# Attention on one core: the order of the row-maximum slots, their waits, and where four projections stand

### What is the reference?

```python
qkv = x @ W_qkv
q, k, v = (to_heads(t) for t in split(qkv, 3))
q, k = apply_rope(q), apply_rope(k)
dots = einsum('bhid,bhjd->bhij', q, k) * 64 ** -0.5
dots = where(causal, -max, dots)
attn = softmax(dots)
out = relu(einsum('bhij,bhjd->bhid', attn, v) @ W_o1) @ W_o2
```

### Which lines change?

All left slots now come ahead of the right ones that follow them: slots 6 to 13 are left 8 to left 15, slots 14 to 19 the right ones. The wait of a slot is split: it waits for a query chunk when it is the first to need it, and for a key chunk when it is the first to need that. A slot n of head 0 stands at step 16 + n, so query chunks 2 and 3 (counted from 0) are first needed at steps 22 and 26, key chunks 2 and 3 at steps 30 and 32; before, both chunks 2 were waited for at step 22, both chunks 3 at step 28. The projections 4 to 7 move from steps 12, 15, 18 and 21 to 13, 17, 20 and 24, and V jobs 0 to 2 from steps 22 to 24 to 21 to 23.

```diff
@@ slots_of_head
     slots = [[whole(0, 0), whole(1, GRP)], [whole(2, 0), whole(3, GRP)]] + [[whole(i, 0)] for i in range(4, SB)]
-    for i in range(SB, SB + GT, 2):
-        slots += [[left(i)], [left(i + 1)], [right(i, 0), right(i + 1, GRP)]]
-    for i in range(SB + GT, QT):
-        slots += [[left(i)], [right(i, 0)]]
-    return slots
+    slots += [[left(i)] for i in range(SB, QT)]
+    slots += [[right(i, 0), right(i + 1, GRP)] for i in range(SB, SB + GT, 2)]
+    return slots + [[right(i, 0)] for i in range(SB + GT, QT)]
+
+
+def chunks_needed():
+
+    queries, keys = [0], [0]
+    for slot in slots_of_head():
+        queries.append(max(queries[-1], max(i // GT + 1 for i, *_ in slot)))
+        keys.append(max(keys[-1], max((first + nb - 1) // GT + 1 for _, _, _, first, nb, _ in slot)))
+    return queries, keys
@@
 SLOTS, PIECES_S = slots_of_head(), pieces_of_head()
+Q_CHUNKS, K_CHUNKS = chunks_needed()
@@
-        9: ("qk", 3, 1), 12: ("qk", 4, 1), 15: ("qk", 5, 1), 16: ("mrow", 1, 0), 18: ("qk", 6, 1), 21: ("qk", 7, 1),
-        22: ("v", 0, 1), 23: ("v", 1, 1), 24: ("v", 2, 1), 25: ("turn", 0, 0), 26: ("out", 0, 0), 27: ("out", 1, 0),
-        28: ("v", 3, 1), 29: ("turn", 1, 0), 30: ("out", 2, 0), 31: ("out", 3, 0), 35: ("turn", 2, 0),
+        9: ("qk", 3, 1), 13: ("qk", 4, 1), 16: ("mrow", 1, 0), 17: ("qk", 5, 1), 20: ("qk", 6, 1),
+        21: ("v", 0, 1), 22: ("v", 1, 1), 23: ("v", 2, 1), 24: ("qk", 7, 1), 25: ("turn", 0, 0), 26: ("out", 0, 0),
+        27: ("out", 1, 0), 28: ("v", 3, 1), 29: ("turn", 1, 0), 30: ("out", 2, 0), 31: ("out", 3, 0), 35: ("turn", 2, 0),
@@ peek
-                top = max(i for i, *_ in SLOTS[n])
-                if h == 0 and (n == 0 or top // GT > max(i for i, *_ in SLOTS[n - 1]) // GT):
-                    pe.wait_ge(stacked[0], q_count(p, top // GT + 1))
-                    pe.wait_ge(stacked[1], k_count(p, top // GT + 1))
+                if h == 0 and Q_CHUNKS[n + 1] > Q_CHUNKS[n]:
+                    pe.wait_ge(stacked[0], q_count(p, Q_CHUNKS[n + 1]))
+                if h == 0 and K_CHUNKS[n + 1] > K_CHUNKS[n]:
+                    pe.wait_ge(stacked[1], k_count(p, K_CHUNKS[n + 1]))
```

### What did one profiled run look like?

One profiled execution on the slowest core, in us unless ns is written; L12 is line 12 of the kernel. 1 busy time (PEld: TensorE's weight loads), 2 busy tenths in 40 slices (PEclk: granted clock), 3 DMA queues, 4 the chain that ended last, 5 costly groups with the idle time before them and its releaser, 6 DMA issues. The chain is left out here.

```text
span 5066.7 us, 84689 instructions
## 1 busy us (share of the span) xinstructions
PE 3697.3 (73%) x28907; PEld 2605.5 (51%) x28907; DVE 3704.5 (73%) x4463; ACT 2570.4 (51%) x4134; POOL 2389.1 (47%) x1532
## 2 busy tenths in 40 slices
PE   2997645555555569948936998999989898994595
PEld 1663224444434446637813665666656565663484
DVE  6993579999999989930067888888888888885101
ACT  1222456666666632222214676777767676784221
POOL 0220268888888832220034666656656666600202
PEclk9998767777777789959958999999999999996697
DMA  2000001001101000024532222222222222202254
GB/s 86 0 0 4 7 21 32 30 29 30 31 29 29 30 28 0 0 96 153 162 118 55 55 54 48 47 49 68 52 64 53 52 53 54 52 10 91 73 181 155
DMA packets 236314, 276.23 MB, mean 55 GB/s; under 512 B 63820, under 2 KB 183557, under 8 KB 234561
## 3 DMA queue, kind: packets, MB, share of 16 engines
q1 hardware_dynamic: 223056, 244.85, 17.8%
q0 software_dynamic: 8704, 24.35, 1.4%
q10 hardware_dynamic: 4224, 2.76, 0.2%
HBM read 152.60 MB, written 36.04 MB: 37 GB/s over the span
## 5 line engine op out<-in xcount | busy, mean ns | idle before, releaser
L2247 DVE TENSOR_TENSOR att_b_prob_low<-att_b_prob,att_b_prob_high 128x1024 f16<-128x1024 f32 (+2 forms) x640 | 780.4, 1220 | 64.0 <-ACT att_b_prob_high L2214 55.2
L2274 DVE TENSOR_REDUCE att_b_neg_max<-att_b_peek 128x1 f32<-128x1024 f32 (+1 forms) x748 | 667.8, 906 | 143.1 <-PE att_b_peek L2102 115.8
L2212 ACT ACTIVATE att_b_prob<-att_b_score,att_soft 128x1024 f32<-128x1024 f32 (+2 forms) x640 | 633.7, 990 | 219.9 <-PE att_b_score L2125 145.7
L1030 PE MATMUL mix_scan_hT<-ident,mix_scan_h 128*128 128x128 f32 x1024 | 248.7, 389 | 536.1 <-DVE mix_scan_h L978 502.1
L2214 ACT ACTIVATE att_b_prob_high<-att_b_score,att_soft 128x1024 f16<-128x1024 f32 (+2 forms) x640 | 630.8, 986 | 10.1 <-PE att_b_o L2153 3.6
L1030 PEld LDWEIGHTS mix_scan_hT<-ident,mix_scan_h 128*128 128x128 f32 x1024 | 172.5, 197 | 650.7 <-DVE mix_scan_h L978 443.9
L2149 PE MATMUL att_b_o<-att_b_vh,att_b_prob_high 128*128 128x65 f16 x4352 | 464.4, 195 | 36.9 <-DVE att_b_prob_low L2247 27.5
L2123 PE MATMUL att_b_score<-att_b_q_both,att_b_k_twice 128*128 128x512 f16 (+3 forms) x1280 | 450.5, 352 | 31.4 <-ACT att_b_prob_high L2214 21.9
L2149 PEld LDWEIGHTS att_b_o<-att_b_vh,att_b_prob_high 128*128 128x128 f16 x4352 | 402.4, 98 | 128.8 <-DVE att_b_prob_low L2247 73.5
L2153 PE MATMUL att_b_o<-att_b_vh,att_b_prob_low 128*128 128x65 f16 x4352 | 463.2, 194 | 0.0
L2151 PE MATMUL att_b_o<-att_b_vl,att_b_prob_high 128*128 128x64 f16 x4352 | 462.7, 193 | 0.0
(11 more groups left out here) (344 smaller groups left out, 9612.7 us busy)
## 6 DMA issues: line engine op xcount, KB each, us to landing
moe_w<-in_L_ffn_W_dram SPq DMA_DIRECT2D x64, 1024.0 KB, 8.1
mix_scan_b_row<-mix_b_rows SPq DMA_DIRECT2D x128, 256.0 KB, 3.2
att_b_crossed<-att_b_raw SPq DMA_DIRECT2D x512, 64.0 KB, 2.0
att_b_q_both<-att_b_halves SPq DMA_DIRECT2D x240, 64.0 KB, 2.0
att_b_k_twice<-att_b_halves SPq DMA_DIRECT2D x240, 64.0 KB, 2.0
moe_slots_in<-moe_route_zero SPq DMA_DIRECT2D x2, 4096.0 KB, 14.6
moe_exp_x<-moe_slots_in SPq DMA_DIRECT2D x32, 256.0 KB, 4.5
moe_slots_out<-moe_exp_y POOLq DMA_DIRECT2D x32, 256.0 KB, 6.5
```

Of the source, the lines that this page charges most:

```text
L1030: last = pe.transpose(hT_ps[:, j * D + m * P:j * D + (m + 1) * P], hs[:, b * W + m * GRP + t * P:b * W + m * GRP + (t + 1) * P], ident[:, :])
L2212: act.activation(prob[:, at:at + width], score[m % 2][:, 0:width], ACT.Exp, scale=soft[:, 0:1])
L2247: dve.tensor_tensor(prob_low[:, at:at + width], prob[:, at:at + width], prob_high[:, at:at + width], ALU.subtract).then_inc(low_ready, 1)
L2274: last = dve.tensor_reduce(neg_max[:, first + col:first + col + 1], peek_bank(kind, s)[:, base:base + nb * P], AX.X, ALU.max, negate=True)
```

### How fast was the old version?

| | us |
|---|---|
| median of 3 runs | 5061.44 |
| lowest, highest | 5059.96, 5062.1 |
| profiled execution, its own time | 5068.41 |
| its span in the profile | 5066.7 |

### What did the forecast say?

In the attention stage it took TensorE as eight or nine tenths busy, VectorE close behind, with TensorE stopping once per pair at step 22. Sum: 5061 - 80 - 10 - 10 + 40 + 15 = 5016 us, range 4985 to 5046.

### Faster or slower?

The kernel needs nearly the same time, 0.28% less.

| | us |
|---|---|
| before, median of 9 runs (lowest, highest) | 5061.44 (5052.89, 5065.8) |
| after, median of 9 runs (lowest, highest) | 5048.92 (5032.84, 5052.96) |
| ratio, 95% interval | 0.9972, 0.996 to 0.9983 |
| after, span of the profiled execution | 5047.3 |

The kernel became faster, but by 12.5 us and not by the 45 us forecast; the time lies outside the stated range of 4985 to 5046 us.

The account below looks back on a forecast made before the run.

Parts of the forecast that it names:

- ScalarE's shorter waits: ScalarE's waits for GpSimd before copying a projection (150.5 us in all) shrink, mostly behind other engines; 10 us gained.
- a cost of 15 us for VectorE: Eight full-width maxima in a row, partly beside the V jobs, press VectorE: 1 us a pair, 15 us lost.
- the stop at step 22: TensorE's wait there for query and key chunks together goes: about 5.3 us times 15 pairs, 80 us gained.
- 10 more for the clock: Matmuls right after the step 22 stop run at a lower granted clock; 0.7 us a pair, 10 us gained.
- the new stop at step 26: TensorE waits for the last query chunk, stacked behind the last key job's crossing: 2.7 us a pair, 40 us lost.
- the chain at 7.7 us: Before step 26: four crossing issues, four stacking issues and 2.0 us to land make 6.8 us, with ScalarE's copy 7.7.
- under two steps of 2.87 us, about 5 us: TensorE's time until the peek of step 26, taken from 1835 us over 640 steps.

### Why the change gave 12 us and not 45

**The cause.** The change holds two parts that work against each other. The new order of the slots with its separate waits is worth 90 us: with it alone, the side jobs left where they were, the kernel took 4975.15 us, against 5065.06 us for the kernel before in the same series. No run took the order and the split of the waits apart. The new table of side jobs gives 74 us of that back (4975 to 5049 us). Of these, 47 us come from the last key projection at step 24: SyncE issues in order, and the stacking of the last query chunk, needed at step 26, stands behind that job's crossing. With that one stacking issued ahead of the crossing the kernel took 5002.41 us, with the last key job put back to step 21, and three V jobs behind it, it took 5001.6 us. The other 26 us (5001.6 to 4975.15 us; ratios to before 0.9875 and 0.9822) come from moving projections 4, 5 and 6. All that the forecast had for that move were ScalarE's shorter waits, 10 us gained. This is its largest miss, 36 us. The last key job adds 7 us (47 for 40) and a cost of 15 us for VectorE that did not come takes away, so that forecast and result lie 33 us apart.

**Right: the stop at step 22 goes, forecast at 80 us and 10 more for the clock.** TensorE's idle time there was 81.4 us, and none is left. The slots alone gained 90 us, the sum of the two terms; how much of it is the clock was not measured, and 7.7 us of idle time at step 26 were left in it.

**Right in kind, too small: the new stop at step 26.** The forecast named it, with its mechanism: four crossing issues, four stacking issues and 2.0 us to land behind the last projection. It put the chain at 7.7 us from the end of the projection; in the pair read it took 7.8 us, from the end of the matmuls near 3013.3 us to the peek at 3021.11 us. The step that failed here was the time that TensorE has meanwhile: "under two steps of 2.87 us, about 5 us". That was the stage's mean step. TensorE fell idle at 3016.82 us (3021.11 less 4.29), 3.5 us after those matmuls, since only two short pieces of scores and their weighings, one peek and one short transposing job lay between. The stop was 3.8 us a pair (56.6 us in 15), not 2.7. And each stop was priced at its idle time alone, while that of step 22 had been given 0.7 us more for the clock. Behind this stop the granted clock was 0.58 for 3 us and ScalarE and VectorE had run dry, so that step 26 took 8.12 us with it and 4.00 us with the chunk stacked first. The term was forecast at 40 us; removing it gave 46.5 us with 18.2 us of stop still left, so all of it is worth more.

**Wrong in sign: ScalarE's shorter waits count 10 us of gain.** They fell from 150.5 to 29.3 us, and the time to step 22 did not move (61.2 and 61.1 us a pair). GpSimd sets it: in the pair read it rotates the first six chunks, from 2951.42 to 3005.34 us, with no pause over 0.31 us, and with one of its five operations left out of the kernel after the same 22 steps took 54.8 us and the kernel 4955.1 us. (For the kernel before only the trace says so: there too no pause over 0.31 us.) TensorE now runs ahead to step 18 (45.4 us instead of 48.7) and stops there for key chunk 1, 58.4 us in all where it was 5.8; the forecast has no stop at step 18. Here the waits of ScalarE had hidden behind the pace of GpSimd; taken away, they came out as a wait of TensorE. The moves of projections 4 to 6, read between two kernels that both have the new slots and the last key job at step 21 (4975.15 and 5001.6 us), cost 26 us. Summed over 15 pairs of the two traces, steps 0 to 22 took 13.9 us longer with the moves (929.5 and 915.6 us) and steps 22 to 30 10.1 us longer (386.8 and 376.7 us). The stretch with the stop at 18, behind which the granted clock was 0.53 for 3 us, thus holds a little over half; what the rest comes from is not shown.

**Not seen: 15 us for eight full-width maxima in a row on VectorE.** The slots alone brought all of the 90 us that the stop and the clock were reckoned at, and there VectorE was busy 1533 of 1680 us (1443 in the kernel before). With the sine multiplication left out and the chunk stacked first it was busy 1537 us (1442 in the kernel after), and the two gains of 46.5 and 94 us still came in full. That this cost of 15 us did not come hid nearly half of the 36 us above, which is luck and no merit of the forecast. No run varied the row of maxima by itself.

Step by step from kernel to kernel: 5065 - 90 (slots and waits) + 26 (projections 4 to 6) + 47 (last key job behind SyncE's order) = 5048 us, measured 5049. These terms are differences of the same four kernels, so that the sum closes proves nothing more; only the 47 us has a second source, the 46.5 us of the chunk stacked first. The forecast had -80 - 10 - 10 + 40 + 15.

Each landing of a stacking DMA took 2.0 us at the median in the traces. The Trainium skill, page "DMA: Bandwidth & Descriptors", section "Anatomy of one DMA", gives about 2.0 us of fixed cost for a DMA on GpSimd's path, most of it the receipt of the write. SyncE's is another path, but its 64 KB stackings landed after the same time, and no run here shows what it consists of. The same page, section "Issuing engines are not separate DMA queues", says that issuing from several engines saves only the sequencer's issue time. In this case the issue time and its order were what counted: the four issues of the crossing took 2.46 us on SyncE, and putting them behind the four of the stacking gained 46.5 us.

### What carries over to other kernels?

A relaxed wait and a later job are two changes, and each is to be run alone: here the first was worth 90 us and the second cost 74. Before a producer is moved later, list everything that its issuing engine sends behind it in program order; the stacking that TensorE needed at step 26 was tied to a job it did not use. When a new wait is priced, count the consumer's time between the two points from those very steps and not from the mean step, and add the clock and the drained engines behind the stop.

### What had not been expected of the hardware

Removing one GpSimd operation of five (the sine multiplication, 185.0 us over 116 in the kernel before, 1.6 us each) shortened the first 22 steps by 6.3 us a pair, close to four times that operation, as many as there are rotations up to key chunk 1, although GpSimd is busy only 1064 of 1680 us. An engine at 63% in the mean was the pace of more than half of each pair. Gains from the two bottlenecks added in full: 46.5 and 94 us alone, 151 us together; with runs of one kernel up to 20 us apart, the 11 us above the sum are not clear of noise.
